# A third buffer of split weights, and work moved between phases, in a Mamba-2 layer with feed-forward on one core

## The chip, the cores and the metric

The kernel runs on one core of a Trainium2 chip. Five engines work from queues of their own and meet at semaphores: PE (TensorE, matrix products into PSUM), DVE (VectorE), ACT (ScalarE), POOL (GpSimd) and SP (SyncE), which here only issues DMAs. The metric is the device time of one execution in microseconds (us), the median of several.

## What is computed

The input is x, 1024 tokens of width 512. The layer adds a Mamba-2 block and then a feed-forward block, each around a layer norm. Cut to what matters:

```python
proj = layernorm(x) @ in_proj_w.T              # gate, hBC, dt
hBC  = silu(causal_conv(hBC, 4 taps))          # hs, B, C
dt   = softplus(dt + dt_bias)                  # 128 heads of 64
# a scan over 8 chunks of 128 tokens, for each head:
Y    = (C B^T * exp(segsum(A dt))) @ (hs dt)   # inside the chunk
     + C @ state * exp(cumsum(A dt))           # from earlier chunks
     + D * hs
xg   = Y * silu(gate)
y    = (xg / rms(xg, groups of 1024)) * norm_weight @ out_proj_w.T
x    = x + layernorm(y)
h    = layernorm(x)
x    = x + layernorm((silu(h Wg^T) * (h Wu^T)) Wd^T)
```

## The kernel before

Every large product is made of float32 numbers that are split in two: `w_hi` is the weight rounded by ACT to the matrix format, `w_lo` is what DVE gets by subtracting it, and PE adds three products (hi hi, hi lo, lo hi; `project` at lines 57 to 63, `out_rows` at 68 to 70). A weight tile `w_raw` (128 x 512) comes by a DMA of SP into one of four buffers; `w_hi` and `w_lo` have two buffers each. So a split of tile n needs raw n loaded and the product of tile n-2 done.

The program has three parts. The **prologue** normalises x, makes dt and its running sums, and goes through eight groups of B and C tiles; the groups 3 to 6 of ACT are a loop. Between groups 1 and 2 the running sums are in PSUM banks 2 and 3; ACT reads them twice, for the table of exponentials `ecs` and for `part[0]`, and DVE once, for `rest` (semaphore `s_keep`). PE's next product `b_c(1)` into these banks waits for DVE. SP stores `ecs` with 32 DMAs behind its own loop over groups, ahead of the last weight loads; POOL stores `part` with 48 DMAs.

**heads** holds the scan: eight groups J of 16 heads, each with two **units** q of 8 heads and then 16 steps that multiply the gated and normalised output by `out_proj`. A unit has two phases. In its four **tiles** i = 0 to 3, PE projects a tile (`hs_tile`, 24 matmuls), ACT copies it to `hb` with the first tap (line 1129), DVE adds three taps (1243), ACT takes the silu (1148), POOL multiplies by D into `hsc` (1361), PE transposes (1402), and ACT evacuates the transposes to `rows_sb` (1075). `hs_tile` of tile i waits for the taps of tile i-2, since they share banks. In its eight **chunks** PE makes the scan's products (1463, 1471, 1483) from `xdec` and `carried` (POOL, 1346 and 1372), `state` (DVE, 1267) and `m_t` (ACT 1087, DVE 1214), and between them the halves of the gate projection, which ACT evacuates (1100).

Each queue is in order and written by hand. For tile i before, ACT has hb, the evacuation of tile i-2, `split_hi` of weight i+2, in the second unit also a square and a silu of the gate of the first unit, and the silu of the tile; DVE has the taps, `split_lo` of weight i+2, and in the second unit the gate product of the first unit's tile i (1223). The squares of the first unit's xg are made by ACT in the second unit (1114) and added to `sq_acc` by POOL (1352): tile 1 before POOL's product of tile 3, tiles 2 and 3 in the first two chunks. ACT and DVE go through groups 1 to 7 as a loop, PE as straight code.

**ffn** is the feed-forward part; it splits with `ffn_split_hi` and `ffn_split_lo`.

## Time and profile before

| | us |
|---|---|
| median of 3 runs | 1984.64 (1984.46 to 1988.3) |
| the profiled execution | 1986.51 |
| its span, first to last instruction | 1984.7 |
| PE busy | 1889.2 (95%) |
| DVE, ACT, POOL busy | 1394.6, 1090.5, 520.0 |
| mean granted clock of TensorE | 0.991 |

The profile is one execution taken by the hardware profiler. The prologue ends near 182 us, and the eight groups fill the time to about 1770, some 198 us each and alike; group 3 of the eight begins its projections near 769. Matmuls are pipelined and their ends are modelled, so PE's busy share overstates its work; the waits view tells what an engine waited for and how long. A wait for several semaphores is put down to the one that came last. In the timelines the product of one tile shows as DVE's "x3" for the three taps. An instruction that follows another at once on ACT or DVE shows a start some 0.1 us before the other's end.

### The profile page before, as it was taken

What the parts mean: (1) busy time and instruction counts of PE and PEld (TensorE: products, weight loads), DVE (VectorE), ACT (ScalarE), POOL (GpSimd) and SP (SyncE); (2) the same over time, 40 slices, a digit from 0 to 9 for tenths busy, and PEclk for the clock granted to TensorE, in tenths of its full rate; (3) what the DMA queues carried; (4) which work ended last, traced back from release to release, by engine and by line L of the source; (5) the groups of instructions that cost most, each with busy time, mean ns of one, the idle gap of its engine ahead of it and who ended that gap; (6) DMA issues with size and microseconds to landing.
All of it is one profiled execution on the core that took longest, in us unless ns stands there. A gap on an engine that the chain in (4) does not pass through costs nothing. (4 is left out here: it accounts for less than half of the span.)

```text
span 1984.7 us, 30913 instructions
## 1 busy us (share of the span) xinstructions
PE 1889.2 (95%) x10834; PEld 1531.5 (77%) x10834; DVE 1394.6 (70%) x1646; ACT 1090.5 (55%) x1350; POOL 520.0 (26%) x373
## 2 busy tenths in 40 slices
PE   6798999999999999999999999999999999968997
PEld 5687877787778777877787778778877787757886
DVE  7766778677857785778577857785778577873236
ACT  4533676467646764676467646764676467632233
POOL 1340351035103510351035103510351035200001
PEclk9999999999999999999999999999999999989999
DMA  2365434343434343434343434343434343511122
GB/s 92 96 183 176 146 120 134 112 144 119 134 113 144 120 133 112 144 120 133 113 144 121 132 113 144 120 133 113 144 121 132 113 144 122 173 53 38 48 70 90
DMA packets 121770, 240.79 MB, mean 121 GB/s; under 512 B 18560, under 2 KB 45824, under 8 KB 121664
## 3 DMA queue, kind: packets, MB, share of 16 engines
q1 hardware_dynamic: 119280, 235.27, 38.3%
q0 software_dynamic: 2384, 3.94, 0.6%
q8 instruction: 87, 1.43, 0.3%
q14 instruction: 19, 0.16, 0.0%
HBM read 221.33 MB, written 17.83 MB: 120 GB/s over the span
## 5 line engine op out<-in xcount | busy, mean ns | idle before, releaser
L60 PE MATMUL psum<-xT_hi,w_hi 128*128 128x512 f32 x1336 | 543.9, 407 | 24.1 <-DVE w_lo L1059 11.0
L62 PE MATMUL psum<-xT_hi,w_lo 128*128 128x512 f32 x1336 | 523.8, 392 | 0.0
L61 PE MATMUL psum<-xT_lo,w_hi 128*128 128x512 f32 x1336 | 522.8, 391 | 0.0
L1361 POOL TENSOR_TENSOR hsc<-hb,cpar 128x1024 f32<-128x1024 f32 x64 | 137.3, 2146 | 887.0 <-ACT hb L1148 887.0
L1243 DVE SCALAR_TENSOR_TENSOR hb<-psum,cpar,hb 128x1023 f32<-128x1023 f32 x189 | 242.2, 1282 | 129.7 <-ACT hb L1129 125.2
L60 PEld LDWEIGHTS psum<-xT_hi,w_hi 128*128 128x128 f32 x1336 | 252.0, 189 | 97.9 <-issue 23.8
L62 PEld LDWEIGHTS psum<-xT_hi,w_lo 128*128 128x128 f32 x1336 | 251.9, 189 | 55.7
L61 PEld LDWEIGHTS psum<-xT_lo,w_hi 128*128 128x128 f32 x1336 | 252.4, 189 | 47.6
L1214 DVE TENSOR_TENSOR m_t<-m_t,bcg 128x1024 f32<-128x1024 f32 x128 | 185.4, 1448 | 94.3 <-ACT m_t L1087 92.8
L68 PE MATMUL psum<-w_hi,g_hi 128*128 128x512 f32 x512 | 206.1, 403 | 3.0 <-DVE g_lo L1296 2.6
L70 PE MATMUL psum<-w_hi,g_lo 128*128 128x512 f32 x512 | 203.0, 396 | 0.0
L69 PE MATMUL psum<-w_lo,g_hi 128*128 128x512 f32 x512 | 202.8, 396 | 0.0
L1082 ACT ACTIVATE psum<-psum 128x1024 f32<-128x1024 f32 x128 | 129.5, 1012 | 130.7 <-PE psum L1408 130.7
L1346 POOL TENSOR_TENSOR xdec<-rows_sb,dts 128x512 f32<-128x512 f32 x112 | 146.4, 1315 | 129.3 <-PE psum L1471 123.9
L1063 DVE SCALAR_TENSOR_TENSOR w_lo<-w_raw,nwt,w_hi 128x512 fp32r<-128x512 f32 x128 | 96.0, 750 | 95.9 <-ACT w_hi L1052 95.9
L1052 ACT ACTIVATE w_hi<-w_raw,nwt 128x512 fp32r<-128x512 f32 x128 | 92.2, 721 | 127.3 <-PE psum L70 126.7
L1100 ACT ACTIVATE gate<-psum 128x512 f32<-128x512 f32 x128 | 76.5, 598 | 136.7 <-PE psum L62 136.7
L1483 PEld LDWEIGHTS psum<-m_t,rows_sb 128*64 128x64 f32 x2048 | 109.2, 136 | 53.8 <-issue 30.5
L1087 ACT ACTIVATE m_t<-psum,ln_bound 128x1024 f32<-128x1024 f32 x128 | 142.7, 1115 | 10.3
L1059 DVE TENSOR_TENSOR w_lo<-w_raw,w_hi 128x512 fp32r<-128x512 f32 x126 | 124.6, 989 | 33.1 <-ACT w_hi L1049 33.1
L1483 PE MATMUL psum<-m_t,rows_sb 128*64 128x128 f32 x2048 | 140.1, 279 | 2.8
L1129 ACT ACTIVATE hb<-psum,cpar 128x1024 f32<-128x1024 f32 x63 | 75.8, 1204 | 99.2 <-PE psum L62 86.2
(151 smaller groups left out, 2942.3 us busy)
## 6 DMA issues: line engine op xcount, KB each, us to landing
bcg<-bcg_scratch SPq DMA_DIRECT2D x128, 768.0 KB, 4.9
w_raw<-w_main SPq DMA_DIRECT2D x256, 256.0 KB, 2.7
edec<-ecs_scratch SPq DMA_DIRECT2D x224, 128.0 KB, 4.6
w_raw<-w_ffn SPq DMA_DIRECT2D x22, 256.0 KB, 2.5
w_raw<-w_down SPq DMA_DIRECT2D x22, 256.0 KB, 2.6
w_raw<-w_bcdt SPq DMA_DIRECT2D x17, 256.0 KB, 2.9
bcg_scratch<-hb SPq DMA_DIRECT2D x8, 512.0 KB, 3.4
bcg_scratch<-pb_st SPq DMA_DIRECT2D x8, 512.0 KB, 3.6
```

Of the source, the lines that this page charges most:

```text
L60: pe.matmul(out, w_hi[:, w], x_hi[:, kc, cols], start=(kc == 0), stop=False)
L61: pe.matmul(out, w_hi[:, w], x_lo[:, kc, cols], start=False, stop=False)
L62: last = pe.matmul(out, w_lo[:, w], x_hi[:, kc, cols], start=False, stop=(kc == KC - 1))
L68: pe.matmul(out, x_hi[:, rows], w_hi[:, :], start=first, stop=False)
L69: pe.matmul(out, x_hi[:, rows], w_lo[:, :], start=False, stop=False)
L70: return pe.matmul(out, x_lo[:, rows], w_hi[:, :], start=False, stop=final)
L1087: act.activation(m_t[c % 2][:, :, :], D.rearrange("p (r n) -> p r n", r=2), ACT.Exp, bias=a["ln_bound"][:, :], scale=-1.0).then_inc(s_dexp, 1)
L1214: dve.tensor_tensor(v, v, bcg[c % 2][:, :, 2, :].unsqueeze(1).to_broadcast([P, 2, UP, P]), ALU.mult).then_inc(s_m, 1)
L1243: dve.scalar_tensor_tensor(hb[i % 2][:, s:], U[i % 2][:, :L - s], cpar[:, 4 * q + i, TAPS - 1 - s:TAPS - s], hb[i % 2][:, s:], ALU.mult, A ...
L1346: pool.tensor_tensor(pairs(xdec[c % 2][:, :]), pairs(hst[:, c, :]), by_head(0, c, q), ALU.mult).then_inc(s_xdec, 1)
L1361: pool.tensor_tensor(hsc[:, 4 * q + i, :], hb[i % 2][:, :], cpar[:, 4 * q + i, TAPS + 1:TAPS + 2].to_broadcast([P, L]), ALU.mult).then_inc ...
L1483: last = pe.matmul(YD[r * HD:(r + 1) * HD, tok(i)], hst[:, c, x0:x0 + HD], m_t[s][:, r, tok(i)], start=True, stop=True)
```

## The change

`w_hi` and `w_lo` get a third buffer, `slot(J, n) = (32 J + n) % 3`, and a split waits for the product of tile n-3 in place of n-2. Since the slot depends on J, the loops of ACT and DVE over the groups become straight code. In a tile, `split_hi` comes ahead of hb on ACT, and `split_lo` ahead of the taps on DVE. The square of the first unit's tile 1 moves on ACT from the second unit's tile 3 to behind its gate half 1, its addition on POOL from ahead of tile 3's product to behind the first `xdec`, and gate half 2 on ACT from ahead of chunk 0's exponential to behind it. In the prologue ACT copies the sums once to `acum`; `part[0]`, `rest` and `ecs` are made from the copy, `b_c(1)` waits for the copy alone, `ecs` is made after group 2, and its 32 DMAs are issued by POOL behind its 48.

```diff
-        w_hi = [sb(f"w_hi{s}", [P, KC * P], F32R) for s in range(2)]
-        w_lo = [sb(f"w_lo{s}", [P, KC * P], F32R) for s in range(2)]
+        w_hi = [sb(f"w_hi{s}", [P, KC * P], F32R) for s in range(3)]
+        w_lo = [sb(f"w_lo{s}", [P, KC * P], F32R) for s in range(3)]
...
-        ecs = sb("pecs", [HEADS, NC, P], F32)
+        ecs, acum = w1[:, :].rearrange("p (c t) -> p c t", c=NC), m0
...
-                sp.wait_ge(s_ecs, 1)
-                for J in range(G):
...
-                            sp.dma_start(ecs_dram[J, q, :, r, :, :].rearrange("c i t -> i c t"), ecs[h:h + UP, :, :])\
-                              .then_inc(s_ecst, 16)
...
+                pool.wait_ge(s_ecs, 1)
+                for J in range(G):
...
+                            pool.dma_start(ecs_dram[J, q, :, r, :, :].rearrange("c i t -> i c t"),
+                                           ecs[h:h + UP, :, :]).then_inc(s_ecst, 16)
...
-                    act.activation(ecs[:, :, :], banks(2, 2).rearrange("p (c t) -> p c t", c=NC), ACT.Exp)\
-                       .then_inc(s_ecs, 1)
-                    act.activation(part[0][:, :], banks(2, 2), ACT.Copy).then_inc(s_parta, 1)
+                    act.activation(acum[:, :], banks(2, 2), ACT.Copy).then_inc(s_acum, 1)
+                    act.wait_ge(s_acum, 1)
+                    act.activation(part[0][:, :], acum[:, :], ACT.Copy).then_inc(s_parta, 1)
...
                 act.activation(lnd_part[1][:, :], lnd_rest[:, :], ACT.Copy).then_inc(s_lnd, 1)
+                act.activation(ecs[:, :, :], acum[:, :].rearrange("p (c t) -> p c t", c=NC), ACT.Exp)\
+                   .then_inc(s_ecs, 1)
                 with act.Fori(3, G - 1) as g:
...
-                    dve.wait_ge(s_ecs, 1)
                     dve.wait_ge(s_parta, 1)
-                    dve.tensor_tensor(rest[:, :], banks(2, 2), part[0][:, :], ALU.subtract).then_inc(s_keep, 1)
+                    dve.tensor_tensor(rest[:, :], acum[:, :], part[0][:, :], ALU.subtract).then_inc(s_keep, 1)
...
                     if isinstance(g, int) and g == 1:
-                        pe.wait_ge(s_keep, 1)
+                        pe.wait_ge(s_acum, 1)
...
+            def slot(J, n):
+
+                return (JW * J + n) % 3
...
-                s = n % 2
+                s = slot(J, n)
                 act.wait_ge(s_raw[n % 4], 16 * (JW // 4) * J + 16 * (n // 4 + 1))
-                wait(act, s_mm, JW * J + n - 1)
+                wait(act, s_mm, JW * J + n - 2)
...
                         m = tile4(J, q, i)
+                        split_hi(act, J, first + i + 2)
                         act.wait_ge(s_mm, JW * J + first + i + 1)
...
-                        split_hi(act, J, first + i + 2)
-                        if q and i >= 2:
-                            square(J, 0, i - 2)
+                        if q and i == 2:
+                            square(J, 0, 0)
...
                     evacuate_gate(J, q, 1)
+                    if q:
+                        square(J, 0, 1)
                     split_hi(act, J, first + UP + 2)
-                    evacuate_gate(J, q, 2)
...
+                        if c == 0:
+                            evacuate_gate(J, q, 2)
...
-                with act.Fori(1, G) as J:
+                for J in range(1, G):
...
                         m = tile4(J, q, i)
+                        split_lo(dve, J, first + i + 2)
                         dve.wait_ge(s_tap, m + 1)
...
-                        split_lo(dve, J, first + i + 2)
...
-                        if q and i == 3:
-                            add_squares(J, 1)
                         pool.wait_ge(s_silu, tile4(J, q, i) + 1)
...
                     scale_decay(J, q, 0)
+                    if q:
+                        add_squares(J, 1)
```

PE's `hs_tile`, `gate_half` and `out_rows` take `w_hi[slot(J, n)]`; DVE's group loop becomes `for J in range(1, G)` too, and the feed-forward part uses buffers 1 and 2.

In the rows below the name says which buffer is meant (`w_hi1`, `w_raw0`), and `h_mm` counts PE's projections, `h_raw0` the loads. On ACT, first unit of group 0, tiles 1 and 2, before:

```order
L1148 ACTIVATE hb1<-hb1 128x1024 [waits h_taps2]
L1129 ACTIVATE hb0<-psum,cpar 128x1024 [waits h_skip,h_tr,h_mm]
L1075 ACTIVATE rows_sb<-psum 128x8x128 [waits h_tr]
L1049 ACTIVATE w_hi0<-w_raw0 128x512 [waits h_mm,h_raw0]
L1148 ACTIVATE hb0<-hb0 128x1024 [waits h_taps2]
```

and on ACT at the same place with the change:

```order
L1153 ACTIVATE hb1<-hb1 128x1024 [waits h_taps2]
L1054 ACTIVATE w_hi1<-w_raw0 128x512 [waits h_mm,h_raw0]
L1135 ACTIVATE hb0<-psum,cpar 128x1024 [waits h_skip,h_tr,h_mm]
L1080 ACTIVATE rows_sb<-psum 128x8x128 [waits h_tr]
L1153 ACTIVATE hb0<-hb0 128x1024 [waits h_taps2]
```

The split, with its wait for a load, moved from behind hb to between a silu and the next hb. On DVE at tile 2 of the same unit, before:

```order
L1059 TENSOR_TENSOR w_lo1<-w_raw3,w_hi1 128x512 [waits h_hi]
L1243 SCALAR_TENSOR_TENSOR hb0<-psum,cpar,hb0 128x1023 [waits h_tap]
L1243 SCALAR_TENSOR_TENSOR hb0<-psum,cpar,hb0 128x1022 [waits h_taps0]
L1243 SCALAR_TENSOR_TENSOR hb0<-psum,cpar,hb0 128x1021 [waits h_taps1]
L1059 TENSOR_TENSOR w_lo0<-w_raw0,w_hi0 128x512 [waits h_hi]
```

and with the change:

```order
L1064 TENSOR_TENSOR w_lo1<-w_raw0,w_hi1 128x512 [waits h_hi]
L1252 SCALAR_TENSOR_TENSOR hb0<-psum,cpar,hb0 128x1023 [waits h_tap]
L1252 SCALAR_TENSOR_TENSOR hb0<-psum,cpar,hb0 128x1022 [waits h_taps0]
L1252 SCALAR_TENSOR_TENSOR hb0<-psum,cpar,hb0 128x1021 [waits h_taps1]
L1064 TENSOR_TENSOR w_lo2<-w_raw1,w_hi2 128x512 [waits h_hi]
```

The subtraction of w_raw0 moved from behind tile 2's taps to ahead of them. On POOL, second unit, from the last product of the tiles to the first `carried`, before (the first row is the addition of tile 1):

```order
L1352 TENSOR_TENSOR sq_acc<-sq_acc,gate 128x1024 [waits h_sa]
L1358 REGISTER_ALU
L1361 TENSOR_TENSOR hsc<-hb1,cpar 128x1024 [waits h_silu]
L53 REGISTER_ALU [waits h_dts,h_tev]
L1346 TENSOR_TENSOR xdec0<-rows_sb,dts 128x512 [waits h_s]
L1346 TENSOR_TENSOR xdec1<-rows_sb,dts 128x512 [waits h_s]
```

and with the change (of the same tiles, up to the addition of tile 2):

```order
L1367 TENSOR_TENSOR hsc<-hb1,cpar 128x1024 [waits h_silu]
L53 REGISTER_ALU [waits h_dts,h_tev]
L1354 TENSOR_TENSOR xdec0<-rows_sb,dts 128x512 [waits h_s]
L53 REGISTER_ALU [waits h_sq]
L1360 TENSOR_TENSOR sq_acc<-sq_acc,gate 128x1024 [waits h_sa]
L1354 TENSOR_TENSOR xdec1<-rows_sb,dts 128x512 [waits h_s]
```

The addition stands between `xdec0` and `xdec1`, behind a wait for its square (`h_sq`). On ACT in the prologue, where the loop begins, with the change (`pw1` is `ecs`; before, there is neither its row nor the loads of lines 601, 485 and 593):

```order
L601 ACT_TABLE_LOAD
L601 ACTIVATE pw1<-pm0 128x1024
L603 UNCONDITIONAL_BRANCH
L603 ISA
L53 ISA [waits p_raw0]
L485 ACT_TABLE_LOAD
L485 ACTIVATE w_hi0<-w_raw0 128x512 [waits p_mm]
...
L593 ACT_TABLE_LOAD
L593 ACTIVATE hb0<-hb0 128x1024 [waits p_cv]
```

The exponential came in ahead of the loop, and two table loads into each of its passes.

## Rows read from the trace of the kernel before

**Rows 1.** Page, part 1: busy us (share of the span) and instructions of each engine.

```profile
PE 1889.2 (95%) x10834; PEld 1531.5 (77%) x10834; DVE 1394.6 (70%) x1646; ACT 1090.5 (55%) x1350; POOL 520.0 (26%) x373
```

**Rows 2.** Waits, whole span: engine line <- what it waited for: us, times, longest.

```profile
PE psum L60 <- DVE w_lo L1059: 11.0, 17, 2.0
PE psum L1463 <- DVE state L1267: 5.6, 8, 0.7
PE psum L1402 <- ACT hb L1148: 5.1, 8, 0.6
PE psum L839 <- DVE prest L691: 2.6, 1, 2.6
```

**Rows 3.** Timeline, ACT, first unit: start, us, line, operation, out<-in, [idle before <-releaser].

```profile
780.00 1.06 ACT L1148 ACTIVATE hb<-hb 128x1024 f32<-128x1024 f32 x1 [2.17 <-DVE hb L1243]
780.97 1.19 ACT L1129 ACTIVATE hb<-psum,cpar 128x1024 f32<-128x1024 f32 x1
...
799.39 1.06 ACT L1148 ACTIVATE hb<-hb 128x1024 f32<-128x1024 f32 x1 [0.21 <-DVE hb L1243]
```

**Rows 4.** Timeline, DVE, first unit, tile 1: taps, then w_lo.

```profile
782.19 3.92 DVE L1243 SCALAR_TENSOR_TENSOR hb<-psum,cpar,hb 128x1023 f32<-128x1023 f32 x3 [1.62 <-ACT hb L1129]
786.02 0.68 DVE L1059 TENSOR_TENSOR w_lo<-w_raw,w_hi 128x512 fp32r<-128x512 f32 x1
```

**Rows 5.** Timeline, ACT, group 0, first unit, tiles 2 and 3.

```profile
197.65 0.63 ACT L1049 ACTIVATE w_hi<-w_raw 128x512 fp32r<-128x512 f32 x1 [3.60 <-DMA w_raw<-w_main]
...
204.31 1.06 ACT L1148 ACTIVATE hb<-hb 128x1024 f32<-128x1024 f32 x1 [0.21 <-DVE hb L1243]
```

**Rows 6.** Timeline, POOL, first unit, tile 0.

```profile
781.22 1.90 POOL L1361 TENSOR_TENSOR hsc<-hb,cpar 128x1024 f32<-128x1024 f32 x1 [68.55 <-ACT hb L1148]
```

**Rows 7.** Timeline, POOL, second unit, the first two chunks.

```profile
680.04 3.06 POOL L1346 TENSOR_TENSOR xdec<-rows_sb,dts 128x512 f32<-128x512 f32 x2
683.38 2.54 POOL L1352 TENSOR_TENSOR sq_acc<-sq_acc,gate 128x1024 f32<-128x1024 f32 x1 [0.28 <-ACT gate L1114]
...
686.88 3.35 POOL L1352 TENSOR_TENSOR sq_acc<-sq_acc,gate 128x1024 f32<-128x1024 f32 x1
```

**Rows 8.** Timeline, DVE, second unit, the first two chunks.

```profile
682.11 1.54 DVE L1059 TENSOR_TENSOR w_lo<-w_raw,w_hi 128x512 fp32r<-128x512 f32 x1
...
686.32 1.69 DVE L1214 TENSOR_TENSOR m_t<-m_t,bcg 128x1024 f32<-128x1024 f32 x1 [1.48 <-ACT m_t L1087]
687.96 2.81 DVE L1059 TENSOR_TENSOR w_lo<-w_raw,w_hi 128x512 fp32r<-128x512 f32 x1
...
691.73 0.69 DVE L1267 TENSOR_TENSOR state<-carried,psum 128x512 f32<-128x512 f32 x1 [0.36 <-POOL carried L1372]
```

**Rows 9.** Timeline, DVE, prologue, ahead of the loop's first taps.

```profile
96.28 3.21 DVE L500 TENSOR_TENSOR w_lo<-w_raw,w_hi 128x512 fp32r<-128x512 f32 x2
```

**Rows 10.** Timeline, PE, first unit: the last transposes.

```profile
800.51 1.09 PE L1402 MATMUL psum<-ident,hb 128*128 128x128 f32 x8
```

**Rows 11.** Timeline, ACT, second unit: silu of tiles 0 and 3, squares of 2 and 3.

```profile
656.32 1.06 ACT L1148 ACTIVATE hb<-hb 128x1024 f32<-128x1024 f32 x1
...
676.28 1.07 ACT L1148 ACTIVATE hb<-hb 128x1024 f32<-128x1024 f32 x1
...
682.15 2.02 ACT L1114 ACTIVATE gate<-hsc 128x1024 f32<-128x1024 f32 x2
```

**Rows 12.** Windows, prologue: us, busy PE PEld DVE ACT POOL, PEclk, DMA share, GB/s.

```profile
79.00:82.00 3.00, 3.00 (x17) 3.00 (x17) 0.00 (x0) 0.00 (x0) 0.00 (x0) 0.58 0.00 0
161.30:164.00 2.70, 2.64 (x12) 2.19 (x13) 2.26 (x3) 1.41 (x2) 0.00 (x0) 1.00 1.01 283
```

**Rows 13.** Groups by line and shape: busy us, mean ns | idle before.

```profile
L1104 ACT ACT_TABLE_LOAD x16 | 20.5, 1283 | 0.3
```

**Rows 14.** Timeline, ACT, prologue, last group.

```profile
159.95 0.63 ACT L485 ACTIVATE w_hi<-w_raw 128x512 fp32r<-128x512 f32 x1 [3.71 <-DMA w_raw<-w_bcdt]
```

**Rows 15.** Timeline, the DMA queue of SP, prologue.

```profile
145.01 12.29 SPq L431 DMA_DIRECT2D ecs_scratch<-pecs  x32
```

More of the change, by code:

```diff
@@ L1327, in _ @@
                 norm_group(0, True)
-                with dve.Fori(1, G) as J:
+                for J in range(1, G):
                     norm_group(J, False)
@@ L1433, in gate_half @@
                     pe.wait_ge(s_lo, JW * J + n + 1)
-                    last = project(pe, GATE[s], w_hi[n % 2], w_lo[n % 2], xT_hi, xT_lo,
+                    last = project(pe, GATE[s], w_hi[slot(J, n)], w_lo[slot(J, n)], xT_hi, xT_lo,
                                    slice(s * BANK, (s + 1) * BANK))
@@ L1526, in ffn @@
         a[n] for n in ("w_hi", "w_lo", "w_raw", "hb", "mv", "rstd", "eps_t", "stats"))
+    w_hi, w_lo = w_hi[1:], w_lo[1:]
     between = Between(a)
```

21 lines of the change are left out of this document (11 added, 10 removed).

## The prediction

> **What bounds the kernel now.** I read the page first: TensorE is busy 95% of the span, every other engine far less [rows 1]. A busy PE is no proof, so I took the waits view next. In the eight groups PE waits almost nowhere: 11.0 us in 17 places for a `w_lo`, 5.1 us in 8 for the silu of a tile, 5.6 us in 8 for `state` [rows 2]. So PE is the bound with about 22 us of small waits, and everything beside it has little slack. Whatever is put into the chain that feeds PE is paid at once when that slack is gone. The timelines of ACT, DVE, POOL and PE then give the slack at the three places that the change touches. I number the tiles of a unit 0 to 3 and call its two phases the tiles and the chunks.
>
> **Part 1, splits ahead of the taps.** A tile's chain runs ACT hb, DVE three taps, ACT silu, ACT hb of the next tile. In the first unit the silu of tile 0 starts at 780.00 and the next hb at 780.97 [rows 3], the taps follow 1.22 later and take 3.92 [rows 4]: 6.15 us per tile if nothing else is in it. Before, w_hi came behind hb, in the shadow of the taps, and w_lo behind the taps, where it costs PE the `w_lo` waits. The change takes w_lo off PE's path, worth up to 0.6 us at two places of a group. But ACT now does w_hi between silu and hb. Its 0.63 us [rows 5] less the usual 0.1 of overlap is 0.53, on the chain in each of the three steps: 6.15 + 0.53 = 6.68.
>
> DVE must now finish w_lo before the taps. w_hi starts 0.97 after the silu starts and ends at 1.60, so w_lo could start at about 1.66. At that time POOL runs the product of line 1361: it starts 1.22 after the silu's start and takes 1.90 [rows 3, 6]. The trace has no w_lo against this product, but it has w_lo against POOL's other products. The one at 687.96 took 2.81 and ended 0.54 after POOL's addition of 686.88 had ended; the one at 682.11 took 1.54 and ended 0.55 after POOL's pair of 680.04 [rows 7, 8]; in the prologue two took 3.21 [rows 9]. Alone it takes 0.68 [rows 4]. So a w_lo that comes second waits for POOL to finish and then needs 0.55. Here that is 1.22 + 1.90 + 0.55 = 3.67 after the silu's start; the taps start 0.09 before its end, at 3.58, and the next silu at 3.58 + 3.92 + 0.03 = 7.53. Bounds for a step: 6.68 without the block, 7.53 with it. I take 7.53, as all blocked cases of the same shapes behave alike.
>
> The page SBUF — State Buffer of the Trainium skill, section Who interferes with whom, says that a DVE instruction with two SBUF inputs is shut out for the whole of a GpSimd instruction that reads SBUF, and that issue order decides who blocks. By that rule the product of line 1361 blocks w_lo; no row here shows this pair.
>
> First unit, groups 1 to 7: the last silu starts at 780.00 + 3 x 7.53 = 802.6 in place of 799.39 [rows 3], **+3.2 us**. PE's last transposes begin at 800.51 [rows 10], 0.06 behind that silu's end already now, so PE moves by as much. What PE gained at tile 2 is lost again there. 7 x 3.2 = 22.4.
>
> Second unit, all groups: DVE's gate product follows the taps at once and POOL's product ends about 0.1 earlier, so a step is 7.45. 656.32 + 3 x 7.45 = 678.7 against 676.28 [rows 11], **+2.4 us**; the square that leaves this phase gives 0.6 back, but the silu then waits for the taps and not for ACT. 8 x 2.4 = 19.2.
>
> First unit of group 0: ACT's w_hi of w_raw0 waits 3.60 us for its DMA and starts at 197.65 [rows 5]. Before, hb of tile 2 had gone ahead of it; now it stands behind it. hb at 198.2, silu at 198.2 + 1.24 + 3.92 = 203.4, last silu one step later at 210.9 against 204.31 [rows 5]: **+6.6**. Bounds: 0 if the transfer came 6 us earlier, 7 as it is.
>
> **Part 2, the addition in the chunks of the second unit.** POOL's addition of tile 1 stood among the tiles, where POOL idles. Now it comes behind the first xdec, and it waits for its square. ACT's squares of tiles 2 and 3 began at 682.15 [rows 11]; this one goes ahead of the w_hi and the gate half before them, at about 681.2, and ends at 682.3. In these 11 us POOL is packed: two xdec 3.06 from 680.04, additions of 2.54 and 3.35 from 683.38 and 686.88 [rows 7], then `carried`. DVE's `state` started at 691.73 on that `carried` [rows 8]. New: addition 682.3 to 684.7, xdec, addition, xdec, addition, carried. Three additions of 2.4, two xdec and one carried of about 1.0 give 692.5 if DVE never takes the port, +0.5 over 691.7. DVE's m_t (1.1) and two w_lo (0.55 each) [rows 8] fall between them: 694.4, +2.7. PE's next step of the scan (line 1463) needs that state; the one after comes behind a DVE chain that starts with it and is already late (the 0.7 us waits on `state` [rows 2]). So PE moves by nearly all. I take **+2.5** (0.5 to 2.7), nearer the blocked end for the same reason as above: 8 x 2.5 = 20. The moved gate half is off the path: PE wants its bank again only a full step of the scan later.
>
> **Part 3, prologue.** Now PE waits 2.6 us for `prest`, and its clock is 0.58 in 79 to 82, which loses 3.0 x 0.42 = 1.3 [rows 2, 12]. With the bank freed after one copy most of the wait goes, and the drop with it: -3.6. The exponential goes ahead of ACT's loop with a table load, and the loop then loads a table ahead of w_hi and one ahead of silu in each pass: 1.28 + 1.06 + 1.28 [rows 3, 13] = 3.6 before the first w_hi, less 1.9 since its w_lo pair no longer meets POOL's product (3.21 against 2 x 0.68 [rows 4, 9]) and 0.3 of a late start: +1.4. In the three later passes the first load runs while PE still makes the products that hb waits for, the second while the taps run: 0 to 1.3 each, I take 0.25 as that cover is about as long as the load: +0.8. SP no longer issues 32 tables in 12.29 us ahead of the weights, for which ACT waits 3.71 [rows 14, 15]: the chain of silu and products behind it gives back 2.6 of these. The 32 go to POOL behind 48 others, some 16 us in which POOL has nothing else; if they took over 40 us the block's end would wait. Sum -3.6 + 1.4 + 0.8 - 2.6 = **-4.0** (-6 to 0).
>
> **Part 4, what comes late next.** In a first unit PE now idles about 2 us before its last transposes. Behind the 2.6 us wait the clock was 0.58, behind the 3.7 us one it was 1.00 [rows 12]. I count half of seven drops at 1.3: +4.6 (0 to 9). In second units a drop lies beside POOL's delay. The unrolled loops of ACT and DVE cost nothing: group 0 was straight code before and had the same spacings (from the silu behind the w_hi of 197.65 to the last one 6.1 us [rows 5]).
>
> **Sum.** 22.4 + 19.2 + 6.6 + 20 - 4.0 + 4.6 = 68.8. The profiled execution took 1986.5 (span 1984.7 and 1.8 around it), the median of the runs is 1984.6; I add to the median: **2053 us**. Its own range: with 0.5 per group in part 2 and no drops 2033, with all drops and part 2 at its end 2063, and drops in second units too 2080.
>
> **Rivals.**
> *No block by line 1361.* If that product lets w_lo through, a step is 6.68. First unit: 780.00 + 20.0 = 800.0 against 799.39, +0.7; second +0.1; group 0 +5.7. Sum 4.9 + 0.8 + 5.7 + 20 - 4 = 27: **2012**. For it: no row of this pair. Against: every w_lo that met a POOL product was blocked.
> *The third buffer pays (the other side).* If ACT's hb were held by PE's transposes and not by ACT's own order, w_hi would fit in that idle time, and PE would lose its waits for w_lo (11.0) and silu (5.1) [rows 2], and 4 in the prologue: **1964**. It decides at the point where the idle before hb exceeds 0.53 per tile. In the first unit silu to silu took (799.39 - 780.00) / 3 = 6.46 [rows 3], only 0.3 over the chain's 6.15, so it speaks against.
> *The clock falls in both units.* Sixteen drops of 1.3 that nothing hides, and some in the chunks: 64.2 + 21 and more, **2085 to 2100**.
> That the change does not do what it says is out: its order shows each move.
>
> **How the numbers follow.** Forecast 0.73, no block 0.11, third buffer pays 0.10, clock 0.06. A run can tell about 0.2% (4 us) from no change; only a narrow piece between the cases lies within it: faster 0.10, same 0.02, slower 0.88. The range 2008 to 2080 holds nearly all of the first two cases, some 0.82.
>
> **What would show it.** Right: w_lo of line 1064 at about 2 us among the tiles, ending 0.55 after POOL's product; silu to silu 7.5; PE waiting 2 us for ACT's silu at the last transposes, and over 1 us for `state` once per group; in group 0 hb of tile 2 behind a DMA wait; four pairs of table loads in the prologue's loop. Wrong: w_lo at 0.68 there, silu to silu at 6.7 or less, or `carried` done as early as before.

## The result, and the profile after

The changed kernel takes 2058.0 us (median of 6 runs, 2056.4 to 2061.6), the kernel before in the same comparison 1986.6. The ratio is 1.0359 (95% interval 1.0349 to 1.0370): 3.6% slower. The forecast was 2053. The profiled execution took 2061.6 with a span of 2059.8, 75.1 more than the span of before.

The page of the changed kernel, part 1, answers to [rows 1]:

```profile
PE 1909.2 (93%) x10834; PEld 1535.8 (75%) x10834; DVE 1459.4 (71%) x1646; ACT 1099.5 (53%) x1360; POOL 513.1 (25%) x405
```

No engine has more work of its own. Of DVE's 65 us more, 50 are the w_lo of line 1064, which are open longer (mean 1.39 us in place of 0.99), 10 are m_t and 6 the additions of line 1287. The waits view of the changed kernel, PE's rows (engine line <- what it waited for: us, times, longest), answers to [rows 2]:

```profile
PE psum L60 <- DVE hb L1252: 19.8, 31, 1.0
...
PE psum L1410 <- ACT hb L1153: 15.0, 15, 1.0
PE psum L1471 <- DVE state L1275: 14.0, 8, 1.8
...
PE psum L1410 <- ACT rows_sb L1080: 13.5, 16, 3.3
PE psum L1471 <- issue: 12.2, 8, 1.6
...
PE psum L1491 <- DVE m_t L1222: 6.4, 8, 0.8
...
PE psum L60 <- DVE w_lo L1064: 1.9, 1, 1.9
```

The change did what it set out to do: PE's 11.0 us of waits for a w_lo are down to 1.9. In their place PE waits for the taps (19.8), the silu (15.0, before 5.1), the evacuation (13.5), and in the second units' chunks for `state` and `m_t` (14.0, 12.2, of which the profile names no cause, and 6.4; before 5.6 in all).

Where in a group the time went shows at four marks of PE: the first product of out_proj, the last transposes of either unit, the next first product. First the kernel before, then the changed one; the mark of before's first unit is in [rows 10].

```profile
721.25 0.50 PE L68 MATMUL psum<-w_hi,g_hi 128*128 128x512 f32 x1
...
875.81 0.66 PE L1402 MATMUL psum<-ident,hb 128*128 128x128 f32 x4 [0.64 <-ACT hb L1148]
...
919.64 0.50 PE L68 MATMUL psum<-w_hi,g_hi 128*128 128x512 f32 x1
```

```profile
748.49 0.50 PE L68 MATMUL psum<-w_hi,g_hi 128*128 128x512 f32 x1
...
830.62 1.09 PE L1410 MATMUL psum<-ident,hb 128*128 128x128 f32 x8 [0.99 <-ACT hb L1153]
...
908.62 0.55 PE L1410 MATMUL psum<-ident,hb 128*128 128x128 f32 x3 [1.01 <-ACT hb L1153]
...
956.00 0.50 PE L68 MATMUL psum<-w_hi,g_hi 128*128 128x512 f32 x1
```

The stretches are 79.26, 75.30 and 43.83 us before, 82.13, 78.00 and 47.38 after: +2.87 up to the first unit's last tile, +2.70 from there through the tiles of the second unit, +3.55 in its chunks. This is group 3. The same marks in groups 1 to 7 give +2.87 to +2.92 for the first stretch; the second is +2.32 to +2.48 in all other groups, as in this one PE also waits 0.48 us for a DMA of `bcg` (at 849.91); the third is +3.54 to +3.61 but for groups 0 and 5, where it is 5.2.

A step is the time from the start of one tile's silu to that of the next. Inside a first unit of the changed kernel the timelines of ACT, DVE and POOL (start, us, operation, [idle before <-releaser]) answer to [rows 3, 4, 6]:

```profile
807.12 1.06 ACT L1153 ACTIVATE hb<-hb 128x1024 f32<-128x1024 f32 x1 [2.69 <-DVE hb L1252]
808.08 0.61 ACT L1054 ACTIVATE w_hi<-w_raw 128x512 fp32r<-128x512 f32 x1
...
814.64 1.06 ACT L1153 ACTIVATE hb<-hb 128x1024 f32<-128x1024 f32 x1 [4.85 <-DVE hb L1252]
...
829.51 1.06 ACT L1153 ACTIVATE hb<-hb 128x1024 f32<-128x1024 f32 x1 [1.51 <-DVE hb L1252]
```

```profile
808.73 2.05 DVE L1064 TENSOR_TENSOR w_lo<-w_raw,w_hi 128x512 fp32r<-128x512 f32 x1 [1.65 <-ACT w_hi L1054]
810.70 3.90 DVE L1252 SCALAR_TENSOR_TENSOR hb<-psum,cpar,hb 128x1023 f32<-128x1023 f32 x3
```

```profile
808.34 1.90 POOL L1367 TENSOR_TENSOR hsc<-hb,cpar 128x1024 f32<-128x1024 f32 x1 [68.38 <-ACT hb L1153]
```

POOL's product ends at 810.24; w_lo, which had come 0.39 later, ends at 810.78, 0.54 after it; the taps follow; the next silu starts 7.52 after the last one. There are 47 w_lo of this kind: they take 1.98 on average and end 0.55 after POOL's product, each of them. Nearly all steps of the sixteen units are 7.44 to 7.53. ACT idles 1.5 to 4.9 us per tile ahead of each silu, so ACT's own work is not the limit.

In the chunks of a second unit, POOL first, then DVE and PE:

```profile
921.74 2.85 POOL L1360 TENSOR_TENSOR sq_acc<-sq_acc,gate 128x1024 f32<-128x1024 f32 x1
924.55 1.05 POOL L1380 TENSOR_TENSOR carried<-state,dts 128x512 f32<-128x512 f32 x1
...
928.60 1.06 POOL L1354 TENSOR_TENSOR xdec<-rows_sb,dts 128x512 f32<-128x512 f32 x1 [0.97 <-PE psum L1479]
...
933.82 1.53 POOL L1354 TENSOR_TENSOR xdec<-rows_sb,dts 128x512 f32<-128x512 f32 x1 [1.07 <-PE psum L1479]
```

```profile
918.00 2.86 DVE L1222 TENSOR_TENSOR m_t<-m_t,bcg 128x1024 f32<-128x1024 f32 x1 [0.28 <-ACT m_t L1092]
...
925.70 0.69 DVE L1275 TENSOR_TENSOR state<-carried,psum 128x512 f32<-128x512 f32 x1 [2.78 <-POOL carried L1380]
...
928.64 1.56 DVE L1287 TENSOR_TENSOR hsc<-hsc,y_off 128x512 f32<-128x512 f32 x1
...
930.94 0.68 DVE L1275 TENSOR_TENSOR state<-carried,psum 128x512 f32<-128x512 f32 x1
...
933.76 0.68 DVE L1287 TENSOR_TENSOR hsc<-hsc,y_off 128x512 f32<-128x512 f32 x1
```

```profile
920.91 1.09 PE L1491 MATMUL psum<-m_t,rows_sb 128*64 128x128 f32 x16 [0.80 <-DVE m_t L1222]
...
926.49 1.13 PE L1471 MATMUL psum<-bcg,state 128*128 128x128 f32 x8 [1.50 <-issue]
...
931.72 1.13 PE L1471 MATMUL psum<-bcg,state 128*128 128x128 f32 x8 [1.75 <-DVE state L1275]
```

And the first `state` of the same unit before:

```profile
890.13 0.69 DVE L1267 TENSOR_TENSOR state<-carried,psum 128x512 f32<-128x512 f32 x1 [0.35 <-POOL carried L1372]
```

`state` starts 17.08 us after the last transposes (925.70 against 908.62); before, it was 14.32 (890.13 against 875.81). So `carried` brings +2.8. PE meets this in three places. First it waits 0.80 for an `m_t`, which POOL's addition of 917.41 to 919.77 had shut out until 920.86. Then it waits 1.50, for which the profile names no cause; `state` had ended 0.10 before, at 926.39. Then it waits 1.75 for the next `state`, where before it waited 0.70.

In group 0 and in the prologue, ACT (the first row is of the kernel before, for the start of its scan; the others are of the changed kernel):

```profile
182.59 1.04 ACT L1148 ACTIVATE hb<-hb 128x1024 f32<-128x1024 f32 x1
```

```profile
92.21 1.06 ACT L601 ACTIVATE pw<-pm 128x1024 f32<-128x1024 f32 x1
93.28 1.28 ACT L485 ACT_TABLE_LOAD   x1
94.58 1.15 ACT L485 ACTIVATE w_hi<-w_raw 128x512 fp32r<-128x512 f32 x2
...
177.59 1.04 ACT L1153 ACTIVATE hb<-hb 128x1024 f32<-128x1024 f32 x1
...
193.17 0.63 ACT L1054 ACTIVATE w_hi<-w_raw 128x512 fp32r<-128x512 f32 x1 [7.10 <-DMA w_raw<-w_main]
...
206.31 1.06 ACT L1153 ACTIVATE hb<-hb 128x1024 f32<-128x1024 f32 x1 [0.68 <-DVE hb L1252]
```

The scan's first silu comes 5.0 us earlier than before, and the last one of that unit 28.72 after it in place of 21.72: the prologue won 5.0, and w_hi, waiting 7.10 us for its load ahead of hb, lost 7.0.

Windows (us, busy PE PEld DVE ACT POOL, granted clock, DMA share, GB/s). Of the changed kernel: the last transposes of a first unit, the chunks of the second unit in groups 0 and 5, and the start of the feed-forward part.

```profile
828.00:831.00 3.00, 2.01 (x11) 1.37 (x10) 1.45 (x2) 1.47 (x3) 0.35 (x1) 1.00 0.03 6
```

```profile
309.00:312.00 3.00, 3.00 (x14) 2.38 (x13) 2.87 (x4) 0.00 (x0) 0.60 (x2) 0.50 0.59 212
```

```profile
1346.30:1349.60 3.30, 3.30 (x17) 3.24 (x17) 3.17 (x4) 0.00 (x0) 0.80 (x1) 0.50 0.77 273
```

```profile
1865.00:1875.00 10.00, 8.59 (x28) 6.93 (x27) 3.66 (x6) 2.68 (x5) 0.00 (x0) 0.50 0.00 0
```

The last one again in a run described below, the prologue's part with one silu, which leaves the scan and the feed-forward part as they were before:

```profile
1787.10:1797.10 10.00, 6.81 (x23) 5.76 (x24) 5.95 (x14) 2.69 (x5) 0.00 (x0) 0.50 0.00 0
```

### The profile page after: what moved, and what is told of

It is laid out like the page before. It is cut to its first block and busy times, and to the rows that moved or that the text cites. A ratio compares the mean times of both kernels' runs of the same rounds, so it can differ in the third digit from the quotient of the medians.

```text
span 2059.8 us, 29940 instructions
## 1 busy us (share of the span) xinstructions
PE 1909.2 (93%) x10834; PEld 1535.8 (75%) x10834; DVE 1459.4 (71%) x1646; ACT 1099.5 (53%) x1360; POOL 513.1 (25%) x405
## 5 line engine op out<-in xcount | busy, mean ns | idle before, releaser
L60 PE MATMUL psum<-xT_hi,w_hi 128*128 128x512 f32 x1336 | 545.5, 408 | 34.6 <-DVE hb L1252 19.8
L1367 POOL TENSOR_TENSOR hsc<-hb,cpar 128x1024 f32<-128x1024 f32 x64 | 121.3, 1895 | 958.1 <-ACT hb L1153 958.1
L1222 DVE TENSOR_TENSOR m_t<-m_t,bcg 128x1024 f32<-128x1024 f32 x128 | 195.3, 1526 | 95.1 <-ACT m_t L1092 94.7
L1064 DVE TENSOR_TENSOR w_lo<-w_raw,w_hi 128x512 fp32r<-128x512 f32 x126 | 175.0, 1394 | 81.8 <-ACT w_hi L1054 81.8
L1153 ACT ACTIVATE hb<-hb 128x1024 f32<-128x1024 f32 x64 | 67.8, 1060 | 162.4 <-DVE hb L1252 162.4
L1471 PE MATMUL psum<-bcg,state 128*128 128x128 f32 x896 | 122.9, 280 | 27.0 <-DVE state L1275 14.0
L1304 DVE TENSOR_TENSOR g_lo<-hsc,g_hi 128x512 fp32r<-128x512 f32 x128 | 88.2, 689 | 84.2 <-ACT g_hi L1185 83.8
```

Of the source, the lines that this page charges most:

```text
L60: pe.matmul(out, w_hi[:, w], x_hi[:, kc, cols], start=(kc == 0), stop=False)
L1064: ins = dve.tensor_tensor(w_lo[s][:, :], w_raw[n % 4][:, :], w_hi[s][:, :].bitcast(F32), ALU.subtract)
L1222: dve.tensor_tensor(v, v, bcg[c % 2][:, :, 2, :].unsqueeze(1).to_broadcast([P, 2, UP, P]), ALU.mult).then_inc(s_m, 1)
```

## The experiments

Times are medians, and each ratio is to the kernel before in the same series, on the same chip. That kernel took 1986.6 in the series of the changed kernel, 1987.3 beside the first, second, fourth and fifth experiment, 1987.4 beside the one with one more wait in the chunks, 1988.9 beside the four of the prologue and of the splits in tile 0, and 1989.2 beside the other three. A difference between two kernels of different series is therefore good to some 2 us only.

**split_lo behind the taps again.** Only DVE's order is changed:

```diff
-                        split_lo(dve, J, first + i + 2)
                         dve.wait_ge(s_tap, m + 1)
...
                                 dve.wait_ge(s_taps[s - 1], m + 1)
+                        split_lo(dve, J, first + i + 2)
```

> The changed kernel with one undo: on DVE split_lo stands behind the three taps again; split_hi stays ahead of hb on ACT. Theory (POOL's product of line 1367 shuts out the w_lo that comes second, so w_lo and not w_hi carries most of the loss): silu to silu falls from 7.44 to 7.53 us to the chain with w_hi alone, 0.97 + 0.53 + 1.24 + 3.92 + 0.03 = 6.69. Three steps per unit, 15 units: 0.75 to 0.85 x 3 x 15 = 34 to 38 us less, group 0's first unit 1 less; PE pays its waits for w_lo again (before: 11.0). 2058 - 36 + up to 11 = 2022 to 2033. Rival 1 (the 0.53 us of w_hi between silu and hb is the loss, w_lo lies in shadow): steps stay over 7.2, 2050 or more. Rival 2 (the straight code or the third buffer costs the time): no change.

Measured: 2023.9 us, ratio 1.0186 (1.0169 to 1.0203), 34 us less than the change. Steps between silus 6.66, PE's waits for w_lo back at 11.4 us. The first theory holds: with w_hi alone between silu and hb a step is 6.66, where the chain with nothing in it takes 6.14, and the larger part was w_lo. For PE the 0.52 is worth little: by its marks a first unit is 0.45 longer than before and a second unit not longer at all. The steps before were not all 6.14 but 6.14, 6.45, 6.80 in a first unit and 6.14, 6.42, 7.40 in a second (19.96 in all, against 3 x 6.66 = 19.98), as ACT's hb of tiles 2 and 3 waited 0.20 and 0.55 for PE's transposes in a first unit, and in a second ACT had a square to do ahead of the last silu (6.80 without it, in the run of the second part alone). So of part 1 some 3 us are due to w_hi in groups 1 to 7, and some 36 to w_lo.

**split_hi behind hb again**, w_lo left ahead of the taps:

```diff
-                        split_hi(act, J, first + i + 2)
                         act.wait_ge(s_mm, JW * J + first + i + 1)
...
                                            scale=cpar[:, 4 * q + i, TAPS - 1:TAPS]).then_inc(s_tap, 1)
+                        split_hi(act, J, first + i + 2)
```

> The changed kernel with the other undo: on ACT split_hi stands right behind hb, ahead of the evacuation; split_lo stays ahead of the taps on DVE. Theory (POOL's product sets the end of w_lo): hb starts 0.97 after the silu, w_hi 2.07, its end 2.70, w_lo from 2.75; POOL's product still ends 1.22 + 1.90 = 3.12 after the silu's start and w_lo 0.55 after that, 3.67 as now. Silu to silu stays 7.4 to 7.5 and the time within 4 us of 2058, though ACT's chain has lost its w_hi. Rival 1 (w_hi on the chain is the loss): 0.53 x 3 x 16 = 25 us less, 2033, steps 6.9. In group 0 the taps of tile 2 wait for the same late load through w_lo, so nothing comes back there by either.

Measured: 2076.5, ratio 1.0444 (1.0427 to 1.0462): 18 us more, where none was expected. The steps are as forecast, 7.44 to 7.52. DVE of this kernel, tiles 0 and 1:

```profile
807.48 0.69 DVE L1064 TENSOR_TENSOR w_lo<-w_raw,w_hi 128x512 fp32r<-128x512 f32 x1 [4.54 <-ACT w_hi L1054]
...
814.74 0.96 DVE L1064 TENSOR_TENSOR w_lo<-w_raw,w_hi 128x512 fp32r<-128x512 f32 x1 [2.74 <-ACT w_hi L1054]
```

In tile 1 w_lo comes 1.1 us later behind the silu, takes 0.96 in place of 2.05, and ends at the same distance from POOL's product (0.55). Its own length was never the cost, its end was. The 18 us are in tile 0, where nothing had to be expected of POOL: ACT waits there for PE's first product, and the change had made w_hi and w_lo in that time. Behind hb they come in turn, and the silu follows hb by 6.31 us (812.03 against 805.72) in place of 5.20: 1.11 x 16 = 18. PE's marks say the same: 1.18 more than the change in a first unit, 1.11 in a second.

**The same with tile 0 as in the change** tests that reading:

```diff
+                        if i == 0:
+                            split_hi(act, J, first + 2)
-                        split_hi(act, J, first + i + 2)
                         act.wait_ge(s_mm, JW * J + first + i + 1)
...
                                            scale=cpar[:, 4 * q + i, TAPS - 1:TAPS]).then_inc(s_tap, 1)
+                        if i:
+                            split_hi(act, J, first + i + 2)
```

> The changed kernel with split_hi right behind hb in tiles 1 to 3, and ahead of it in tile 0; split_lo ahead of the taps everywhere. It repeats the test that cost 18 us where none was expected. Theory (those 18 us came from tile 0 alone: there w_hi and w_lo were made while PE still made the product that hb waits for, and behind hb they stood on the chain, 0.53 + 0.68 = 1.2 us in each of 16 units; in tiles 1 to 3 POOL's product alone sets the end of w_lo): steps 7.44 and the time that of the changed kernel, 2058 (2054 to 2062). Rival (w_hi behind hb costs something in every tile): over 2065. Second rival (w_hi on ACT's chain is worth its 0.53 us after all): 2040 or less.

Measured: 2059.1, ratio 1.0355 (1.0338 to 1.0372), the time of the changed kernel. Taking w_hi off ACT's chain in three of four tiles gives nothing while POOL's product sets the end of w_lo. Both costs lie in parallel: 0.53 of w_hi is hidden under the block.

**POOL's product behind w_lo.** The order of the change is kept, with one wait more:

```diff
                             wait(pool, s_glo, 16 * J)
+                        if i + 1 < UP:
+                            pool.wait_ge(s_lo, JW * J + UT * q + i + 4)
                         pool.tensor_tensor(hsc[:, 4 * q + i, :], hb[i % 2][:, :],
```

> The changed kernel, all its order kept, with one wait added: POOL's product of tile i (line 1367) waits until DVE has finished the w_lo that stands ahead of the taps of tile i + 1 (tiles 0 to 2; the product of tile 3 as it is). Nothing is left out. Theory (the product shuts out the w_lo): w_lo takes 0.68 instead of 1.98 and ends 2.34 after the silu's start, ahead of hb's end; the step is set by w_hi and hb, 6.69; the product slides to 2.4 and hides behind the taps. 0.75 to 0.85 x 3 x 15 = 34 to 38 us less, no waits for w_lo back: 2058 - 37 = 2021 (2018 to 2027). Rival (the step of 7.44 is made by ACT and DVE's own order, the overlap with POOL only goes along): no change, or slower where the product now ends too late for the transposes' buffers.

Measured: 2024.5, ratio 1.0186 (1.0169 to 1.0203), 33.5 us less by adding a wait. DVE with w_lo and the taps of tile 1, then POOL's product of tile 0:

```profile
802.90 0.69 DVE L1064 TENSOR_TENSOR w_lo<-w_raw,w_hi 128x512 fp32r<-128x512 f32 x1 [1.65 <-ACT w_hi L1054]
804.00 3.92 DVE L1252 SCALAR_TENSOR_TENSOR hb<-psum,cpar,hb 128x1023 f32<-128x1023 f32 x3 [0.41 <-ACT hb L1135]
```

```profile
803.67 1.90 POOL L1369 TENSOR_TENSOR hsc<-hb,cpar 128x1024 f32<-128x1024 f32 x1 [4.76 <-DVE w_lo L1064]
```

The same operations, the same sizes; only which of the two starts first has changed, and they no longer overlap. w_lo takes 0.69, the steps are 6.66, and POOL's product lies beside the taps, whose first input is in PSUM, with neither longer than alone. That shows the block.

**The second part undone.** The square of tile 1 back to tile 3 on ACT, its addition back ahead of tile 3's product on POOL:

```diff
-                        if q and i == 2:
-                            square(J, 0, 0)
+                        if q and i >= 2:
+                            square(J, 0, i - 2)
...
-                    if q:
-                        square(J, 0, 1)
...
-                    if q:
-                        add_squares(J, 1)
...
+                        if q and i == 3:
+                            add_squares(J, 1)
                         pool.wait_ge(s_silu, tile4(J, q, i) + 1)
```

> The changed kernel with its second part undone: ACT's square of tile 1 back among the tiles (tile 3), POOL's addition of it back ahead of the product of tile 3. The gate half 2 stays moved. Theory (POOL packed with three additions delays carried, state and PE's product of line 1471, then a second time by a DVE chain pushed behind POOL's xdec): last transposes to the first product of out_proj, 47.4 us now, back to 43.8: 8 x 3.6 = 29 us less, and 1.7 of a clock drop in group 0; 2058 - 30 = 2028. The tiles' steps stay at 7.44, since ACT has the idle time for the square. Rival (the moved gate half, not the addition, holds PE): under 8 us less. Second rival: the addition back among the tiles meets w_lo and lengthens one step by up to 1: 2036.

Measured: 2026.2, ratio 1.0195 (1.0178 to 1.0212), 32 us less; PE's waits for `state` are back to 5.8, and the chunks to 43.7 by PE's marks. The addition with its square it is, not the gate half, which is still moved here. The square and the addition were not moved one by one; the rows above show POOL as the engine that comes late.

**The second part alone** on the kernel before:

```diff
+                        if q and i == 2:
+                            square(J, 0, 0)
-                        if q and i >= 2:
-                            square(J, 0, i - 2)
...
+                    if q:
+                        square(J, 0, 1)
                     split_hi(act, J, first + UP + 2)
-                    evacuate_gate(J, q, 2)
...
+                        if c == 0:
+                            evacuate_gate(J, q, 2)
...
-                        if q and i == 3:
-                            add_squares(J, 1)
...
                     scale_decay(J, q, 0)
+                    if q:
+                        add_squares(J, 1)
```

> The kernel before with the second part alone: square, addition and gate half 2 moved as in the change, two buffers, loops and prologue as before. Theory (the delay of carried and of the DVE chain behind it is made in the chunks alone, whatever the tiles do): 8 x 3.6 = 29 us more, 1987 + 29 = 2016, less up to 0.6 x 8 = 5 where ACT's last step in the second unit loses its square (7.40 to 6.8): 2011 to 2016. Rival (it needs the late tiles of the first part to cost, since only there carried comes late): under 10 us.

Measured: 2013.5, ratio 1.0123 (1.0106 to 1.0140), +24. ACT's last step in the second units is 6.80 in place of 7.40, as the square has left it. So this part costs some 29 in the chunks and gives 5 back among the tiles; in the full change the second is invisible, since w_lo is late there anyway.

**One more wait in the chunks**, on the changed kernel:

```diff
+                        if q and c == 3:
+                            pool.wait_ge(s_y2, done7(J, q, 1))
                         if c + 1 < NC - 1:
                             scale_decay(J, q, c + 1)
```

> The changed kernel, its order kept, with one wait added: in the second unit POOL's xdec for chunk 4 waits until DVE has added y_off of chunk 1 (line 1287). Nothing is left out. Theory (the second wait for state, 1.82 us in each second unit where I had counted on 0.77, is the same shutting out as among the tiles: DVE's addition of line 1287 starts 0.04 us after POOL's xdec and takes 1.56 in place of 0.68): the addition takes 0.68, the next state comes 0.88 us earlier, and so does PE's product of line 1471: 8 x 0.88 = 7.0 less, 2058 - 7 = 2051 (2048 to 2054); the waits of PE for state fall from 26.3 us (14.0 and 12.3) by 7. Rival (the chain is set by carried or by m_t, the addition only goes along): no change.

Measured: 2050.6, ratio 1.0319 (1.0305 to 1.0333), 7.4 less than the changed kernel. DVE and POOL of this kernel:

```profile
925.85 0.68 DVE L1287 TENSOR_TENSOR hsc<-hsc,y_off 128x512 f32<-128x512 f32 x1
```

```profile
926.69 1.06 POOL L1354 TENSOR_TENSOR xdec<-rows_sb,dts 128x512 f32<-128x512 f32 x1 [1.85 <-DVE hsc L1287]
```

PE's wait for `state` is 0.9 at most in place of 1.8 (6.9 us in 8 places in place of 14.0). This was the piece of the second part that the forecast had not seen.

**The prologue alone** on the kernel before, and **with one silu ahead of ACT's loop**:

```diff
                 act.activation(ecs[:, :, :], acum[:, :].rearrange("p (c t) -> p c t", c=NC), ACT.Exp)\
                    .then_inc(s_ecs, 1)
+                act.activation(a["warm"][:, :], eps_t[:, :], ACT.Silu)
                 with act.Fori(3, G - 1) as g:
```

> The kernel before with the third part alone: the sums copied once, part[0], rest and ecs from the copy, ecs after group 2, its 32 DMAs on POOL. Theory (my sum for this part): the wait for the banks and the clock drop behind it -3.6, exponential and its table load ahead of the loop +1.4, two table loads in each pass +0.8, the queue of SP free for the weights -2.6: 1986.6 - 4.0 = 1982.6 (1981 to 1984). In the profile the last projection of the block starts near 179.5 in place of 183.6. Rival (the loads and POOL's DMAs eat what the bank gives): 1985 or more.

> The kernel of the third part alone with one more instruction: ACT takes the silu of one column behind the exponential, ahead of its loop over groups, so that the silu table is there when the loop begins and the loop's two table loads per pass are gone. Theory: in three later passes PE waited 0.86 us more ahead of its projections for w_hi behind a load; 3 x 0.86 less 0.2 for the added instruction = 2.4 less than with the loads: 1980.2. The first pass gains nothing, since a load stands ahead of its w_hi either way. Rival (the loads were hidden and the 0.86 is something else): no difference between the two.

Measured: 1984.0, ratio 0.9980 (0.9971 to 0.9990), and 1983.0, ratio 0.9971 (0.9959 to 0.9983). The third part alone is a gain of 4.8 us; the added silu brings 1.0 more and not 2.4, and the two intervals overlap. The two profiles tell why it is less. First without, then with it:

```profile
PE psum L60 <- DVE w_lo L500: 6.6, 5, 3.9
...
PE psum L840 <- ACT hb L593: 2.2, 2, 1.6
```

```profile
PE psum L60 <- DVE w_lo L500: 4.9, 2, 4.0
PE psum L841 <- ACT hb L593: 3.8, 5, 1.6
```

In the later passes PE no longer waits for w_lo, but as much longer for the silu one place further on: that wait stood behind the other and comes out when it is gone.

**Splits ahead in tile 0 alone**, with three buffers, the silu above and the second part undone; and, as a further step, **one weight further ahead**:

```diff
+                        if i == 0:
+                            split_hi(act, J, first + 2)
-                        split_hi(act, J, first + i + 2)
                         act.wait_ge(s_mm, JW * J + first + i + 1)
...
                             evacuate(J, q, i - 2)
+                        if i:
+                            split_hi(act, J, first + i + 2)
```

```diff
-                        if i:
+                        if J or q:
+                            if i < UP - 1:
+                                split_hi(act, J, first + i + 3)
+                        elif i:
                             split_hi(act, J, first + i + 2)
```

(`split_lo` on DVE in the same places, behind the taps.)

> Three buffers, straight code and the third part as in the changed kernel, with the silu of one column ahead of the prologue's loop; the second part undone; and split_hi and split_lo ahead of hb and of the taps in tile 0 alone, where PE still makes the product that hb waits for and POOL has no product yet; in tiles 1 to 3 they stand where the kernel before has them. Theory (the order costs only where a chain runs beside it): the waits of PE for w_lo at tile 2 (11.0 us in 17 places) go; in first units the silus move with it by up to 0.3 + 0.65 us, in second units by 0.3, since ACT is the limit of their last step (7.40): 7 x 0.9 + 8 x 0.3 = 9, and the prologue 6.4: 1986.6 - 15 = 1971 (1967 to 1976). Rival (the third buffer or the straight code costs something of its own, or a w_lo ahead of tile 0's taps is in the way there too): 1980 or more.

> The kernel with the splits ahead in tile 0 alone, and the third buffer used to go one weight further: behind hb and the taps of tile i it splits the weight of i + 3 (i = 0 to 2) and none in tile 3; group 0's first unit keeps the other order, for its late load. Theory: ACT's last step in a second unit (7.40 us, filled by hb, evacuations, square, gate and w_hi) loses its w_hi, 0.6 us in 8 units: 4 to 5 less than with the first tile alone, 1971 - 4.5 = 1966.5. Rival (a w_lo one tile earlier meets POOL's product or delays the taps): same or slower than the other.

Measured: 1971.0, ratio 0.9912 (0.9897 to 0.9928), and 1968.4, ratio 0.9901 (0.9886 to 0.9916). Steps 6.14, 6.14, 6.44 in a first unit; in the second 6.14, 6.14, 7.05 and, one further ahead, 6.4, 6.1, 6.3. Both beat the kernel before, the second by 1.0%. Between the two the intervals overlap; a group in the profiles is some 0.4 us shorter. PE waits for a w_lo of the scan 2.6 us in 2 places, and for the silu of a tile 0.6 in 2 places, where it was 5.1 before.

The chunks take what they took before (43.7 to 43.8), so no cost of the third buffer or of the straight code shows; neither was run alone. Third buffer, straight code and this order together are worth 14.6 us over the prologue's part (1983.0 to 1968.4, the same series).

**The last addition later, and group 0's loads earlier**, on the best one:

```diff
-                        if q and c < 2:
-                            add_squares(J, c + 2)
+                        if q and c == 0:
+                            add_squares(J, 2)
...
                                                by_head(1, c, q), ALU.mult).then_inc(s_carry, 1)
+                        if q and c == 4:
+                            add_squares(J, 3)
...
+                    for n in range(first + UP, first + UP + early):
+                        load_w(J, n)
                     for i in range(UP):
```

(`early` is 2 in group 0's first unit, else 0.)

> The kernel that splits one weight further ahead, with two more edits. On POOL the addition of tile 3 stands behind carried of chunk 4, where POOL idles 3 us, in place of ahead of carried of chunk 1. On SP the first two weight loads of group 0's scan go ahead of its sums and tables. Theory: PE's wait for state (5.8 us in 8 units) goes, since carried of chunk 1 is ready 3.3 us earlier, and group 0's hb of tile 2 no longer waits for its load, up to 3.4: 1968.4 - 5.8 - 3.4 = 1959 (1957 to 1963). Rival (the addition in its new place delays xdec and carried of chunk 5, or the state was held by something else on DVE): 1965 or more.

Measured: 1983.8, ratio 0.9973 (0.9963 to 0.9984): 15 slower than its base, a miss. POOL was idle at the new place, but DVE was not. POOL, then DVE:

```profile
893.73 3.33 POOL L1373 TENSOR_TENSOR sq_acc<-sq_acc,gate 128x1024 f32<-128x1024 f32 x1
```

```profile
894.78 2.83 DVE L1300 TENSOR_TENSOR hsc<-hsc,y_off 128x512 f32<-128x512 f32 x1
```

DVE's addition, 0.68 alone, waits out the 3.33 us one, and `state` of the next chunk stands behind it: PE waits 16.4 us for `state` in 8 places, its base 5.8. The loads did their part: w_hi in group 0 no longer waits for a DMA, and its unit is 1.4 us shorter from first silu to last (20.5 against 21.9), not 3.4: hb of tiles 2 and 3 then waits 0.40 and 1.40 us for PE's transposes. What those loads are worth alone was not run.

## Why the prediction was right, and where its terms were off

By its own steps, in us of the profiled execution:

| Step | predicted | measured | from |
|---|---|---|---|
| part 1, first units, groups 1 to 7 | 22.4 | 20.2 | PE's marks in each group |
| part 1, second units | 19.2 | 19.3 | PE's marks in each group |
| part 1, first unit of group 0 | 6.6 | 6.9 | PE's mark less the prologue (ACT's silus: 7.0) |
| part 2 | 20 | 8 x 3.57 = 28.6 | PE's marks, the six groups without a drop of the clock |
| part 3, prologue | -4.0 | -5.0 (alone: -4.8) | first silu, own run |
| part 4, clock | 4.6 | 5.2 | PE's marks: 3.3 in the chunks of groups 0 and 5, 1.9 at the end |
| sum | 68.8 | 75.1 | spans |

The profiled execution is the longest of the six; the medians differ by 71.4. So the forecast missed by 2.6 in its sum and by 2.0 in its base, as it added to 1984.6 and the kernel before took 1986.6 in the comparison.

**Part 1** held. A step of 7.53 and 7.45 was forecast, 7.52 and 7.44 were measured, and the two runs that separate the causes agree: with w_lo out of POOL's way, by either means, 6.66 (forecast 6.68). In the first units only the step out of tile 0 is 7.52, the other two are 7.44, since POOL's product starts 1.13 behind the silu there (815.77 against 814.64) and not 1.22 as in tile 0, the only one that was read; 7 x 0.19 of the 2.2 us by which 22.4 was too much come from that. What PE gained at tile 2 was indeed lost again: the waits for w_lo went and those for the taps came. The page SBUF — State Buffer of the Trainium skill, section Who interferes with whom, says that a DVE instruction with two SBUF inputs contends with a GpSimd instruction that reads SBUF, and that issue order decides who blocks; by that rule, the trace agrees: the 47 w_lo that started second waited POOL's product out, at 1.98 on average, and in the pairs of the last section below the one that starts second is the long one.

**Part 2** had the right mechanism and too small a size: 20 against 28.6. The delay of `state` was right (+2.8 against +2.7), though the +2.7 is not what its own terms give: 692.5 with 1.1 and twice 0.55 is 694.7, +3.0. What failed is the step that PE moves by nearly all of the delay and no more: the chunk behind was taken as already late by its 0.7 and unchanged. Counted from the last transposes, PE was 2.5 late at the second of its products of line 1471 (line 1463 before; 17.87 against 15.40) and 3.6 late at the third (23.10 against 19.50). The second piece came since the shift let DVE's addition of line 1287 start 0.04 us behind POOL's xdec, where before it had started 0.10 ahead: 1.56 in place of 0.68. The run with the added wait took this piece away, 7.4 us where 8 x 0.88 = 7.0 was expected.

**Part 3** was right in its sign and near as a sum; the run alone gives -4.8 with an interval of -2.0 to -5.8. Of its four terms the first can be read: the 2.6 us wait for `prest` is gone, and the clock in the window 77 to 80 of the changed kernel is 1.00. The other three were not separated.

**Part 4** named the wrong place. PE's idle time in a first unit did not come as one wait of 2 us ahead of the last transposes but as waits of 0.8, 0.7 and 1.0 for taps, evacuation and silu, and from 312 to 1346 us the granted clock is 1.00 throughout. The drops in the scan stand elsewhere. One of 6.8 us lies in group 0's first unit, behind PE's wait of 3.3 us for an evacuation. Two of 3.4 us at 0.50 lie in the chunks of groups 0 and 5, behind the waits of part 2, and these two stretches take 48.95 and 49.04 us where the other six take 47.4. Why these groups and not the others is open: with the same waits the run of "split_lo behind the taps" has its drop in group 6, and the one with one more wait, where the waits are shorter, has none. From the last group's first product of out_proj to the end the changed kernel takes 1.9 us more (273.46 against 271.53), with the clock at 0.50 for 10.2 us where before it was for 6.8. That is not the change's doing: the prologue's part with one silu, whose code there is that of before, shows the same 10 us and 273.37. That the total is near 4.6 is luck.

**The range** had upper ends that its terms do not give: all seven drops and part 2 at its end make 2059.5 and not 2063, eight drops more 2070 and not 2080. The price of the third rival, 64.2 + 21, is 2070 too and not 2085.

**The rivals.** "No block" (2012) fell by the 1.98 us of w_lo. "The third buffer pays" (1964) fell by its own condition for this order, though the mean step of 6.46 that spoke against it hid that hb waited 0.20 and 0.55 for PE in tiles 2 and 3. With the splits where idle time is, in tile 0 and one weight ahead, the kernel takes 1968.4, 20.5 less than the kernel before beside it, and the rival had added up 20.1 (in the scan 16.1 where 14.6 were measured, in the prologue 4 where 5.9 were). "The clock falls in both units" did not happen: three of the sixteen units show a drop.

## What to carry to other kernels

- An operation moved ahead in a queue to help its consumer is free only where its queue waits anyway: ahead of tile 0's hb both splits were hidden, ahead of the other tiles' they brought a step from 6.14 to 6.66 (w_hi) and to 7.44 (w_lo behind POOL's product). What that costs the kernel depends on the slack that the queue had: the 0.52 cost PE 0.45 us in a first unit and nothing in a second.
- Where DVE reads two SBUF inputs and POOL works too, plan who starts first. A wait added on POOL took 33.5 us off this kernel, and in another run one in the chunks took 7.4; the two were not run together.
- Before putting work on an engine that idles, look at what it shuts out elsewhere in that time; POOL's idle gap was no gap for DVE.

## What the runs showed of the hardware beside this

The same pair of operations falls out either way by a few hundredths of a microsecond. In the changed kernel POOL's xdec at 928.60 takes 1.06 and DVE's addition at 928.64 takes 1.56; five microseconds on, DVE starts at 933.76 and takes 0.68 and POOL at 933.82 takes 1.53. The one that starts second pays, on both engines (alone they take 0.68 and 1.06). All eight second units show the first of the two orders at this place, with DVE 0.04 behind and at 1.56 to 1.57.

How long the second one takes can be told beforehand. In the changed kernel a DVE operation of 128 x 512 with two SBUF inputs that started while POOL worked ended 0.55 us after POOL's in 86 of 87 cases (alone it takes 0.68), and an m_t of 128 x 1024 ended 1.08 to 1.12 after it in all 78.

A change of ACT's table costs no more than its load here: the exponential ends at 93.27, the load takes 1.28, the copy starts at 94.58. The page ScalarE: Activation LUTs of the Trainium skill, section What ACT_TABLE_LOAD costs, gives the same 1283 ns for the load and adds a drain of about 1380 ns, some 2.66 us for every switch to a different set; in this trace 1.31 lies between the two activations, as it does at the median of all 64 loads, and the measurement decides.
